# Halving the stores of the last eight chunks in an eight-core convolution block, with new limits on open stores

## What was changed

From chunk 10 on a store writes one quarter of a full chunk, or half of a small one: 392 KB in place of 784 KB. There are 46 stores in place of 32: numbers 0 to 17 are as before (chunks 0 to 9), 18 to 41 are the quarters of chunks 10 to 15, and 42 to 45 the halves of chunks 16 and 17. The layout of the output in DRAM follows, so a store of 392 KB has 3136 contiguous bytes per partition and not 6272. The table of limits on open stores is rewritten: store 15 waits for the fourth store before it, 16 to 18 for the third, 19 and 20 for the fourth, 21 to 27 for the fifth, 28 to 45 for the fourth. Loads and the engines' instructions stay as they are.

```diff
-LEVELLING = [(range(15, 17), 4), (range(17, 21), 3), (range(21, 25), 2)]
+QUARTERED_FROM = 10
+LEVELLING = [(range(15, 16), 4), (range(16, 19), 3), (range(19, 21), 4), (range(21, 28), 5), (range(28, 46), 4)]
...
 def store_parts(c):
 
-    return [(0, KC // 2), (KC // 2, KC)] if pixels(c) == 2 * HALF else [(0, KC)]
+    whole = KC if pixels(c) == HALF else KC // 2
+    size = whole // 2 if c >= QUARTERED_FROM else whole
+    return [(k, k + size) for k in range(0, KC, size)]
```

## The program it belongs to

```
h = group_conv1x1(x, w1, b1)                     # 8 groups, 512 -> 128 channels
h = relu(bn(h, bn1_g, bn1_b, bn1_m, bn1_v))
h = channel_shuffle(h, G)
h = bn(depthwise3x3(h, dw_w, dw_b), bn2_g, bn2_b, bn2_m, bn2_v)
h = bn(h, bn3_g, bn3_b, bn3_m, bn3_v)
h = bn(group_conv1x1(h, w2, b2), bn4_g, bn4_b, bn4_m, bn4_v)   # 128 -> 512 channels
return relu(x + h)
```

## Baseline

| | before |
|---|---|
| time, median of 3 runs | 157.0 us (156.71 to 157.81) |
| the profiled execution | 158.6 us |
| its span, slowest core (all cores) | 156.9 us (155.0 to 156.9) |
| VectorE busy | 132.1 us (84%) |
| TensorE busy | 127.8 us (81%) |
| ScalarE busy | 127.1 us (81%) |
| HBM read, written by the slowest core | 25.81 MB, 25.69 MB |
| share of time of the input and output queue's packets on the 16 DMA engines | 96.4% |

### One profiled run, no edit

One profiled execution on the slowest core, in us unless ns is written; L12 is line 12 of the kernel. 1 busy time (PEld: TensorE's weight loads), 2 busy tenths in 40 slices (PEclk: granted clock), 3 DMA queues, 4 the chain that ended last, 5 costly groups with the idle time before them and its releaser, 6 DMA issues.

```text
span 156.9 us, 1731 instructions; the slowest of 8 cores (155.0 to 156.9 us)
## 1 busy us (share of the span) xinstructions
PE 127.8 (81%) x528; PEld 54.0 (34%) x528; DVE 132.1 (84%) x172; ACT 127.1 (81%) x172; POOL 8.3 (5%) x30
## 2 busy tenths in 40 slices
PE   6270887999999999999999998999995959899200
PEld 2010342333434434344435333345342524543000
DVE  0619779999999999999999999999999999994300
ACT  3015188999999999999999999999998989999000
POOL 4286000000000000000000000000000000000000
PEclk9999999999999999999999999999999999999975
DMA  3999999999999999999999999999999988899995
GB/s 79 251 325 326 333 323 320 342 340 351 317 338 307 352 330 359 336 326 336 315 381 416 339 353 347 349 350 335 352 347 338 346 322 344 341 371 341 344 350 190
DMA packets 7353, 51.61 MB, mean 329 GB/s; under 512 B 816, under 2 KB 944, under 8 KB 5552
## 3 DMA queue, kind: packets, MB, share of 16 engines
q1 hardware_dynamic: 7344, 51.50, 96.4%
HBM read 25.81 MB, written 25.69 MB: 328 GB/s over the span
## 4 chain that ended last, share of the span: by engine, by line
DVE 57%; issue 16%; DMA 9%; PE 6%; ACT 4%; SPq 1%; DVEq 0%
DVE s_sb L419 55%; DMA x_sb<-x 9%; PE ps L489 4%; DVE s_sb L407 2%; PE ps L476 2%; ACT x_sb L349 1%; ACT ps L343 1%; ACT s_sb L333 1%; ACT r_sb L322 1%; SPq L236 1%; DVE x_sb L455 0%; SPq L246 0%; DVEq L426 0%
## 5 line engine op out<-in xcount | busy, mean ns | idle before, releaser
L419 DVE SCALAR_TENSOR_TENSOR s_sb<-r_sb,const_sb,s_sb 128x770 f32<-128x770 f32 (+7 forms) x144 | 123.2, 922 | 3.6 <-ACT r_sb L322 1.6
L489 PE MATMUL ps<-s_sb,w_sb 128*128 128x392 f32 x256 | 96.5, 511 | 8.5 <-DVE s_sb L419 5.1
L489 PEld LDWEIGHTS ps<-s_sb,w_sb 128*128 128x128 f32 x256 | 44.5, 189 | 60.7 <-ACT ps L343 22.4
L343 ACT ACTIVATE ps<-x_sb,work_sb 128x784 f32<-128x784 f32 (+1 forms) x72 | 64.5, 898 | 0.8 <-POOL work_sb L304 0.8
L349 ACT ACTIVATE x_sb<-ps 128x784 f32<-128x784 f32 (+1 forms) x68 | 53.5, 814 | 2.0 <-PE ps L489 1.9
L476 PE MATMUL ps<-x_sb,const_sb 128*32 128x392 f32 x256 | 27.5, 544 | 8.4 <-DMA x_sb<-x 8.4
L322 ACT ACTIVATE r_sb<-ps,work_sb 128x784 f32<-128x784 f32 (+1 forms) x18 | 17.5, 974 | 12.4 <-PE ps L476 12.4
L476 PEld LDWEIGHTS ps<-x_sb,const_sb 128*32 128x32 f32 x256 | 6.8, 114 | 26.5 <-issue 18.5
L333 ACT ACTIVATE s_sb<-r_sb,work_sb,const_sb 128x784 f32<-128x784 f32 (+1 forms) x11 | 11.4, 1033 | 0.1
L407 DVE TENSOR_SCALAR s_sb<-r_sb,const_sb,work_sb 128x784 f32<-128x784 f32 (+1 forms) x7 | 4.5, 637 | 4.3 <-ACT r_sb L322 4.3
L496 PE MATMUL ps<-s_sb 1*128 1x512 bf16 x8 | 3.6, 626 | 1.4 <-POOL s_sb L273 1.4
(11 more groups left out here) (29 smaller groups left out, 6.4 us busy)
## 6 DMA issues: line engine op xcount, KB each, us to landing
out<-x_sb SPq DMA_DIRECT2D x32, 784.0 KB, 9.6
x_sb<-x SPq DMA_DIRECT2D x14, 1568.0 KB, 41.0
x_sb<-x SPq DMA_DIRECT2D x4, 784.0 KB, 26.3
const_sb<-consts SPq DMA_DIRECT2D x1, 117.5 KB, 2.8
```

The lines of the kernel that those rows point to most:

```text
L343: nc.scalar.activation(pair(t), by_bank(on_chip(c, k, k + 1)), ACT.Identity, bias=bias4[:, k:k + 1]).then_inc(seeded, 1)
L419: nc.vector.scalar_tensor_tensor(dst, rows(r_rows(lo + dr, hi + dr), dc), tap_column(dr, dc), dst, ALU.mult, ALU.add).then_inc(done, 1)
L489: last = nc.tensor.matmul(bank(t, h), w2_sb[:, k * P:(k + 1) * P], s_rows(top, top + HALF_ROWS), start=False, stop=True, skip_group_check= ...
```

## Expected

The prediction took the transfers, not the engines, to bound the kernel where the change acts. From 157.0 us it took 0.8 for the dry stretch and 0.2 for the tail, giving 156.0 us, range 154.6 to 157.6.

## Measured

New time over old: 1.0035, so close to no change.

| | before | changed |
|---|---|---|
| median time of 22 executions each | 157.17 us (156.55 to 158.05) | 157.78 us (157.01 to 160.95) |
| ratio | | 1.0035 [1.0019, 1.0050] |
| profiled execution, its span | 158.6 us, 156.9 us | 157.0 us, 155.3 us |

The change made the kernel 0.35% slower.

What follows compares the result with a forecast made beforehand.

Steps and rivals of the forecast that it cites:

- filling a dry stretch of the store transfers: Where only two big stores may be open, around 120 to 130 us: the dip mostly gone, 0.6 to 0.9 us gained.
- a shorter tail: After the last store's issue: the tail stays as long, perhaps 0.2 us shorter because its last store is smaller.
- the end is bytes divided by the rate plus the time in which the core's DMA engines ran dry: Span's end at 156.9 us: set by bytes still to be written over the rate, plus every earlier dry stretch.
- slices of 179, 61 and 220 GB/s: Three slices of about 1.03 us on core 5, in the dry stretch: (1050 - 460)/350, or 1.7 us lost.
- some of the dip is given back: Five slices after the dip on core 5 average 404 GB/s: some 0.8 us of the loss is already recovered.
- room for 1792 more packets per core: Smaller stores add 1792 packets per core; slices above 400 GB/s were taken to show the DMA engines have room.
- The way to the other side: Last 40 us: fixed packet cost and too shallow an end make them 4% slower, 158.6 us; slower by over 1%: 0.12.
- the first half: Last 40 us, the slower case: packets of 3136 bytes cost a fixed time each; no separate size given.
- the second half: End of the kernel, the slower case: four small open stores are too shallow; no separate size given.

Runs made afterwards that it cites:

- before again: The kernel before, unchanged, run again for the spans of all its cores on the first experiment chip; its mean core took 156.75 us there.
- changed again: The changed kernel, unchanged, run again beside the kernel before on the second experiment chip; slowest core 156.37 us against 155.84.
- small stores, limits of before in bytes: The changed kernel with four small stores open where two big ones were, and 12 from store 32 on; ratio 1.0023 to the kernel before.

## Review

### Why the prediction was wrong

The forecast was 156.0 us, 1 us below the 157.0 known then, with 0.8 us from filling a dry stretch of the store transfers and 0.2 us from a shorter tail. Measured, the change took the kernel from 157.17 to 157.78 us, a ratio of 1.0035 [1.0019, 1.0050].

**The main cause: the dry stretch did a job, and filling it undid that.** Each of a core's 16 DMA engines writes one share of a store, and the kernel waits until all 16 have landed. Before, with the queue full, the 16 shares of a store landed 3.8 us apart (110 to 120 us of the profiled execution, mean over the cores). Where only two stores may be open, the DMA engines that are ahead run dry while those behind still work: in the kernel before, the number of data packets under way sinks to one or two on every core between 122 and 134 us, and on no core to none. After it the shares land 0.85 us apart. The test is a single number: in the kernel before, with its big stores and its packets, three stores were let open in place of two for stores 21 to 24. The dip vanished, the shares still landed 2.9 us apart at the end, and the kernel took 1.0046 [1.0024, 1.0067] of the time before. The changed kernel's shares lie in between: 1.65 us apart at the end, against 1.11 before, and its ratio is 1.0035.

**The step that failed: the end is bytes divided by the rate plus the time in which the core's DMA engines ran dry.** It holds for the mean share, not for the last, and it is the last that ends a kernel. The landing times of a core's last store, counted from the issue of its first one so that an earlier delay drops out, mean over eight cores of one profiled execution each, in us:

```
                                             mean share   last share   apart
before                                            81.45        81.92    0.47
before again                                      81.29        81.81    0.52
changed                                           80.61        81.65    1.04
changed again                                     80.79        81.85    1.06
small stores, limits of before in bytes           80.75        82.02    1.26
big stores, three open                            80.53        82.06    1.54
big stores, two open to the end                   81.26        81.61    0.35
```

With the dip filled by big stores the mean share lands 0.8 to 0.9 us sooner, the gain that was forecast, and the last one 0.1 to 0.3 us later. In the changed kernel the mean share is 0.5 to 0.8 us sooner, and the last one is about where it was. The timed executions say the same of the end: beside the kernel before on one chip, the mean core was 0.41 us later with big stores and three open, and 0.20 us later with the change. The forecast read one core's slices of 179, 61 and 220 GB/s as time lost to the core, but in them most DMA engines had run dry and those that were behind had not.

**The slowest core was left out.** The time is that of the slowest of eight, and the forecast spoke of a single core. Beside each other on one chip, the changed kernel's slowest core is 0.53 us later than before (156.37 against 155.84). Of this 0.20 us is the mean core and 0.33 us (with a standard error of 0.15) the distance from the mean to the slowest, 0.98 us against 0.65. The two cores of a pair, 0 and 1, 2 and 3 and so on, end 0.92 us apart on average in place of 0.51. In the changed kernel with only two small stores open for stores 24 to 29, so with a dry stretch again, the pairs were back at 0.51 us (five executions). So with small stores the differences between the cores went with the dry stretch, and not with the small stores as such. With big stores, letting a third one open raised them from 0.51 to 0.76 us, which is not clear of noise. The small stores with only two open were slower in all (1.0159), since their stretch was too dry: 192 GB/s on core 5 from 125 to 130 us and 312 from 130 to 135, where the kernel before had 230 and then 404. There no data packet at all was under way for 0.6 to 1.0 us on every core between 122 and 134 us, so the DMA engines that were behind stood still as well. A gentler one was not tried.

**That some of the dip is given back was right, and the 0.8 us left for the gain was of the right size for big stores.** Windows of core 4 in the kernel before (busy us by engine, clock, DMA share, GB/s):

```profile
110.00:125.00 15.00, 13.10 (x49) 6.00 (x48) 14.72 (x17) 14.38 (x20) 0.00 (x0) 1.00 1.01 357
125.00:130.00 5.00, 3.13 (x10) 1.60 (x9) 4.96 (x7) 4.29 (x7) 0.00 (x0) 1.00 0.71 259
130.00:135.00 5.00, 4.14 (x13) 2.12 (x13) 4.96 (x8) 5.00 (x7) 0.00 (x0) 1.00 1.01 404
135.00:150.00 15.00, 10.78 (x30) 4.81 (x28) 8.74 (x16) 9.73 (x18) 0.00 (x0) 0.99 1.01 346
```

The dry stretch runs at 259 GB/s, and the next five microseconds at 404. Over 110 to 150 us the mean core moved 344.8 GB/s before (344.4 in another execution of it on another chip) and 351.4 with big stores and three open, which is 40 x 6.6 / 350 = 0.75 us of transfer. With the change it was 348.5, or 40 x 3.7 / 350 = 0.4 us: half of the 0.8 us that the sum took, with whatever the smaller packets cost in this stretch already in it.

**That the DMA engines have room for 1792 more packets per core, and so a cost of nothing for them, was wrong by about 0.3 us.** With 3136 contiguous bytes per partition in place of 6272 from chunk 10 on, and stores and limits left alone, the mean core took 157.07 us against 156.75, 0.32 us more. The ratio of that kernel, 1.0014 [0.9994, 1.0033], doesn't show it by itself; the mean over the cores does, over 12 executions against 35. Where in the kernel it arises no trace shows. The Trainium skill, in "DMA: Bandwidth & Descriptors", section "Why small descriptors are slow (HBM only)", names a fixed overhead of about 3 cycles per packet on the DMA engine's inner bus; with the 850 MHz that the page uses elsewhere, the 1792 / 16 = 112 more packets per engine would be an estimated 0.4 us, and the run's 0.32 us agrees with that.

**The tail was to be 0.2 us shorter, as its last store is smaller.** It was not: from 150 us on the shares of a store land 1.65 us apart in the changed kernel, and 1.11 with the big stores of before. How far the DMA engines are out of step counts for more than the size of the last piece.

**The way to the other side that the prediction named** was packets with a fixed cost together with four small stores being too shallow at the end, for 158.6 us. The direction came true, and the first half has 0.3 us behind it. The transfers were not 4% slower, though: from 110 to 150 us they were 1% faster (348.5 against 344.8 GB/s). And nothing was found for the second half. With the big stores of before and only two of them open from store 21 to the last, which are as many bytes as four small ones (and store 16 limited to 3 in place of 4), the kernel was faster than before, 0.9972 [0.9948, 0.9996], with its shares 0.68 us apart at the end and its pairs 0.49 us. The small stores with the limit opened to 12 at the end had shares 2.15 us apart in place of 1.65, and a ratio of 1.0023 [1.0001, 1.0045] to the kernel before, which can't be told from that of the change. So with small stores the tight limit narrows the spread, but no gain or loss in time is shown for it.

The Trainium skill, in "DMA: Bandwidth & Descriptors", section "Why a DMA increments its semaphore by 16 and not by 1", says that the DMA engines of one transfer finish independently and the semaphore counts them, so that only the full 16 means landed. The trace agrees, with 16 landings per store up to 5.2 us apart in the kernel before.

What stays open: why a DMA engine falls behind, and so why one core of a pair does. The even cores of the pairs end 0.80 us after the odd ones in the changed kernel and 0.09 us before it, on the same chip, and no run here says why. Nor is it settled how the 0.33 us between cores follows from the shares; the two spreads fell together with the dry stretch, but they do not rise in proportion (with big stores and three open the shares are furthest apart, the pairs less so than in the changed kernel). Nor does the time follow the spread of the shares exactly: the small stores with the limit of 12 have the larger spread, 2.15 us, but no larger ratio than the changed kernel. How much of the cost is small packets and how much the missing dry stretch can only be said roughly: 0.3 us was measured for the packets on the mean core, and the one-number edit, without any small packet, costs 0.46% by itself.

### What to carry to other kernels

A dip in the DMA share under a limit on open stores is not free time until it is known which DMA engines idle: look at how far apart the 16 shares of a transfer land, and at the spans of all cores over many executions, before filling it. Where the last of 16 shares and the slowest of eight cores set the end, a short, tight limit ahead of the end or up to it can be worth more than a queue that is always full; here two big stores open from store 21 to the last gained 0.28%, and a stretch that was too tight with small stores, in which every DMA engine ran dry, lost 1.6%. When the expected gain is half a per cent, one profiled execution of each kernel can point the wrong way, as the two did here.

### What the runs showed of the hardware that was not expected

With the queue full, the 16 shares of one 784 KB store land 3 to 4 us apart on average and up to 5.2, longer than the 2.3 us that a store takes at 350 GB/s. So a DMA engine can be more than one whole store ahead of another.

A dry stretch under a limit of two open stores brought the shares from 3.8 to 0.85 us apart, while the DMA engines ahead ran dry and the last one or two still worked. It made the mean share of the last store 0.8 to 0.9 us later than with three open, and the last share no later (0.1 to 0.3 us sooner, one profiled execution each).

After the dry stretch both cores of a pair ran at 404 GB/s from 130 to 135 us (cores 4 and 5 of the kernel before), and the mean of all eight cores was 386, where the steady rate is 345 to 360. Core 5 of it:

```profile
125.00:130.00 5.00, 3.52 (x11) 2.13 (x12) 4.96 (x7) 4.30 (x7) 0.00 (x0) 1.00 0.64 230
130.00:135.00 5.00, 4.14 (x14) 2.12 (x13) 4.86 (x8) 4.89 (x7) 0.00 (x0) 1.00 1.00 404
```

The Trainium skill, in "HBM Reference", section "Specifications (TRN2)", gives each core of a pair about 358 GB/s while both stream. The steady stretches agree with it (mean over the cores 358 GB/s from 82 to 110 us); the five microseconds after the dip lie 8% above it on average over all cores, and there the measurement decides.
